# An attention and mixture-of-experts kernel: opening by halves and passes, output products of the last attention step in other banks, last stores on two queues

### What does this kernel compute?

```
x = x + attention(layernorm(x))        # 8 batches of 512 rows of 256, one head, q, k, v = x Wq^T, x Wk^T, x Wv^T
    score = softmax(q k^T) / 16 ; attention = score v
x = x + ffn(layernorm(x))              # 4096 rows
    shared = silu(xf Sg) * (xf Su) Sd                   # Sg, Su 256x256, Sd 256x256
    probs  = softmax(xf Wr) ; the best 2 of 16 experts   # Wr 256x16
    routed = sum over the two: p * (silu(xf Wg_e) * (xf Wu_e)) Wd_e   # 256x128, 256x128, 128x256
    ffn = routed + shared
```

### Which lines change?

In the opening, the statistics, the power and the shift of the first batch are made for its two halves separately; wqk is made in three passes (hi·hi, lo·hi, hi·lo), each of which starts when its halves are there; Q(0) is made in passes too and goes to banks 6 and 7; T1(0) comes ahead of the transposes of wv, and wv is loaded after the first copy. Eight of the 68 warming products are replaced by sixteen of half the width. In the last attention step, sixteen of the output products, which need only pT_hi of the first two blocks, are issued ahead of the router's product, and the step's output goes to banks 4 and 5 instead of 6 and 7. The banks of the first shared batches and of the last batch's logits change with it. GpSimd's subtraction for the last two experts is split: one half before the last power, the other between two scatters. The last four stores alternate between the queues of SyncE and ScalarE.

```diff
+        def q_banks(i):
+            return bank[6:8] if isinstance(i, int) and i == 0 else T1_BANKS
...
         def down_banks(b):
-            return bank[4:6] if b == EARLY - 1 else bank[6:8]
+            return bank[4:6] if b == 0 else bank[6:8]
...
-                at = [2, 4, 6, 2][FK * b + f]
+                at = [2, 6, 4, 2][FK * b + f]
...
+        def store_last_rows(eng, j):
+            eng.wait_ge(S["last_added"], j + 1)
+            eng.dma_start(out_v[ORDER[B - 1]][:, j * D:(j + 1) * D], res[B - 1][:, j, :]).then_inc(S["out_done"], 16)
...
-            for j in range(NT):
-                store_last_rows(j)
+            for j in range(0, NT, 2):
+                store_last_rows(sp, j)
...
                 for c in range(K * NT):
+                    if c == 3 and isinstance(i, int) and i == B - 2:
+                        lo_of_last_pair(1).then_inc(S["we_l"], 1)
...
-            def lo_of_last_pair():
+            def lo_of_last_pair(h):
                 hold("we_h", B)
-                g.tensor_tensor(we_lo[:, LAST_PAIR], we_raw[:, LAST_PAIR], we_hi[:, LAST_PAIR].bitcast(F32), ALU.subtract)\
-                    .then_inc(S["we_l"], 1)
+                cols = slice((E - 2 + h) * WROW, (E - 1 + h) * WROW)
+                return g.tensor_tensor(we_lo[:, cols], we_raw[:, cols], we_hi[:, cols].bitcast(F32), ALU.subtract)
...
                 if not below(i, B - 1):
-                    lo_of_last_pair()
+                    lo_of_last_pair(0)
                 scale_shift(i, 1)
...
+            hold("pm0_half", 1)
+            g.tensor_tensor(rstd[0][:, 0:NT // 2], var_eps[0][:, 0:NT // 2], minus_half[:, 0:NT // 2], ALU.pow)\
+                .then_inc(S["pm0_half"], 1)
             hold("pm0", 1)
-            g.tensor_tensor(rstd[0][:, :], var_eps[0][:, :], minus_half[:, :], ALU.pow).then_inc(S["pm0"], 2)
+            g.tensor_tensor(rstd[0][:, NT // 2:NT], var_eps[0][:, NT // 2:NT], minus_half[:, NT // 2:NT], ALU.pow)\
+                .then_inc(S["pm0"], 2)
...
-            a.dma_start(wv[:, :, :], wv_in.rearrange("(k p) e -> p k e", p=P)).then_inc(S["wv_in"], 16)
             act.wait_ge(S["w_in"], 16)
             hi(wq_hi[:, :, :], wq[:, :, :], "wqk_raw_hi")
+            a.dma_start(wv[:, :, :], wv_in.rearrange("(k p) e -> p k e", p=P)).then_inc(S["wv_in"], 16)
...
-            act.wait_ge(S["ln0"], 1)
+            act.wait_ge(S["ln0_half"], 1)
...
-            logitsT(B - 1, at=4)
+            logitsT(B - 1, at=6)
...
+            for j in range(1, NT, 2):
+                store_last_rows(act, j)
...
-            stats(0, 0)
-            hold("mv0", 1)
-            v_.tensor_scalar(var_eps[0][:, :], mean_var[0][:, :, 1], EPS, None, ALU.add).then_inc(S["pm0"], 1)
+            stats_of_half(first, "x0_in", "bn0_half", "mv0_half", "pm0_half")
+            stats_of_half(second, "x0b_in", "bn0", "mv0", "pm0")
             dve.wait_ge(S["wqk_raw_hi"], 1)
             lo(wq_lo[:, :, :], wq[:, :, :], wq_hi[:, :, :], "wqk_raw_lo")
+            dve.wait_ge(S["pm0_half"], 2)
+            shift_of_half(first, "ln0_half")
             dve.wait_ge(S["wqk_raw_hi"], 2)
             lo(wk_lo[:, :, :], wk[:, :, :], wk_hi[:, :, :], "wqk_raw_lo")
             dve.wait_ge(S["pm0"], 3)
-            v_.scalar_tensor_tensor(shift[0][:, :], mean_var[0][:, :, 0], -1.0, rstd[0][:, :], ALU.mult, ALU.mult)\
-                .then_inc(S["ln0"], 1)
+            shift_of_half(second, "ln0")
...
+            def wqk_pass(l, r, start=False, stop=False):
+                for m in range(DK):
+                    for k in range(DK):
+                        last = t_.matmul(bank[0][:, m * D:(m + 1) * D], l[:, k, m * P:(m + 1) * P], r[:, k, :],
+                                         start=(start and m == 0 and k == 0), stop=(stop and m == DK - 1 and k == DK - 1),
+                                         skip_group_check=True)
+                return last
+
+            def first_Q():
+                for k in range(DK):
+                    pe.wait_ge(S["xh"], k + 1)
...
+                    for m in range(DK):
+                        t_.matmul(q_banks(0)[m][:, :], wqk_hi[:, k, m * P:(m + 1) * P], xT_hi[:, k, :], start=(k == 0), stop=False)
+                pe.wait_ge(S["wqk_l"], 1)
+                for k in range(DK):
+                    for m in range(DK):
+                        t_.matmul(q_banks(0)[m][:, :], wqk_lo[:, k, m * P:(m + 1) * P], xT_hi[:, k, :], start=False, stop=False)
+                for m in range(DK):
+                    for k in range(DK):
+                        pe.wait_ge(S["xl"], k + 1)
+                        last = t_.matmul(q_banks(0)[m][:, :], wqk_hi[:, k, m * P:(m + 1) * P], xT_lo[:, k, :], start=False, stop=(k == DK - 1))
+                    last.then_inc(S["q_done"], 1)
...
-            for n in range(WARM):
+            for n in range(WARM - 8):
                 t_.matmul(bank[7][:, 0:P], ones[:, :], ones[:, :], start=True, stop=True)
+            for n in range(16):
+                at = n % 2 * P // 2
+                t_.matmul(bank[7][at:at + P // 2, 0:P], ones[:, 0:P // 2], ones[:, :], start=True, stop=True)
+            pe.wait_ge(S["wqk_raw_hi"], 2)
+            wqk_pass(wq_hi, wk_hi, start=True)
+            pe.wait_ge(S["wqk_raw_lo"], 1)
+            wqk_pass(wq_lo, wk_hi)
             pe.wait_ge(S["wqk_raw_lo"], 2)
...
+            wqk_pass(wq_hi, wk_lo, stop=True).then_inc(S["wqk_done"], 1)
...
+            pe.wait_ge(S["xn0_half"], 1)
+            T1(0)
             pe.wait_ge(S["wv_in"], 16)
...
-            pe.wait_ge(S["xn0_half"], 1)
-            T1(0)
-            pe.wait_ge(S["wqk_l"], 1)
-            Q(0)
+            first_Q()
             pe.wait_ge(S["wqk_l"], 2)
             V(0)
+            def last_outputs(i, par):
...
+                pe.wait_ge(S["rank_read"], i - 1)
+                pe.wait_ge(S["ptH"], NT * i + 2)
+                for n in range(NT):
+                    for m in range(2):
+                        outputs(n, m, [(pT_hi, v_hi), (pT_hi, v_lo)])
+                pe.wait_ge(S["ptL"], NT * i + 1)
+                logitsT(i - 1, [x2T_a, x2T_b][1 - par])
+                for n in range(NT):
+                    if n == 2:
+                        logits(i - 1)
...
+                    for m in range(2):
+                        outputs(n, m, [(pT_lo, v_hi)])
+                    for m in range(2, NT):
...
+                        last = outputs(n, m, [(pT_hi, v_hi), (pT_hi, v_lo), (pT_lo, v_hi)])
...
             d_gu(0, 0)
-            pe.wait_ge(S["rank_read"], B - 2)
+            pe.wait_ge(S["x2l"], DK * (B - 1))
             d_gu(0, 1)
...
-            logitsT(B - 1, x2T_c, at=4)
+            logitsT(B - 1, x2T_c, at=6)
...
-            logits(B - 1, at=5)
+            logits(B - 1, at=7)
```

More of the change, by code:

```diff
@@ L263, in block_kernel @@
         T1_BANKS = [bank[5], bank[4]]
-        names = """x0_in x0b_in x1_in x_in w_in wk_in wv_in xn0_half wr_in s_in raw01_in raw_in
+        def q_banks(i):
+            return bank[6:8] if isinstance(i, int) and i == 0 else T1_BANKS
+        names = """x0_in x0b_in x1_in x_in w_in wk_in wv_in xn0_half bn0_half mv0_half pm0_half ln0_half wr_in s_in raw01_in raw_in
             consts pool_step
@@ L505, in store_final @@
                 sp.dma_start(out_v[ORDER[b]], res[b].rearrange("p j d -> p (j d)")).then_inc(S["out_done"], 16)
-            def store_last_rows(j):
-                sp.wait_ge(S["last_added"], j + 1)
-                sp.dma_start(out_v[ORDER[B - 1]][:, j * D:(j + 1) * D], res[B - 1][:, j, :]).then_inc(S["out_done"], 16)
             sp.wait_ge(S["c_out0"], 32 * QUADS)
@@ L699, in q @@
                     act.wait_ge(S["q_done"], DK * i + m + 1)
-                    hi(q_hi[:, m, :], T1_BANKS[m][:, :], "qh")
+                    hi(q_hi[:, m, :], q_banks(i)[m][:, :], "qh")
             def v(i):
@@ L900, in stats @@
                 for j in range(NT):
-                    if k == 0 and j == NT // 2 and isinstance(i, int) and i == 0:
-                        dve.wait_ge(S["x0b_in"], 16)
                     last = v_.bn_stats(stat[k][:, j, :], x[:, bass.ds(i, 1), j, :].rearrange("p b d -> p (b d)"))
@@ L928, in q @@
                     dve.wait_ge(S["qh"], DK * i + m + 1)
-                    lo(q_lo[:, m, :], T1_BANKS[m][:, :], q_hi[:, m, :], "ql")
+                    lo(q_lo[:, m, :], q_banks(i)[m][:, :], q_hi[:, m, :], "ql")
             def v(i):
@@ L942, in residual @@
             def residual(i):
+                at = 6 if below(i, B - 1) else 4
                 dve.wait_ge(S["e_done"], NT * (i + 1))
@@ L953, in residual @@
                     row = x[:, bass.ds(i, 1), n, :].rearrange("p b d -> p (b d)")
-                    last = v_.scalar_tensor_tensor(row, bank[6 + n // 2][:, n % 2 * D:(n % 2 + 1) * D],
+                    last = v_.scalar_tensor_tensor(row, bank[at + n // 2][:, n % 2 * D:(n % 2 + 1) * D],
                                                    prob_scale[:, n:n + 1], row, ALU.mult, ALU.add)
```

(94 more changed lines are left out.)

### Where does the old version spend its time?

How to read it: one execution, slowest core, us unless ns; L and a number is a source line. 1 busy time by engine, 2 the same in 40 slices (tenths; PEclk the granted TensorE clock), 3 DMA queues, 4 the chain that set the end, 5 groups by cost and what they waited for, 6 DMA issues and landing times.

```text
span 377.0 us, 8724 instructions
## 1 busy us (share of the span) xinstructions
PE 367.0 (97%) x2688; PEld 337.0 (89%) x2689; DVE 266.6 (71%) x771; ACT 224.4 (60%) x466; POOL 225.4 (60%) x253
## 2 busy tenths in 40 slices
PE   8899999999999999999899999999999999999994
PEld 8789888898988889898778999999999999888884
DVE  4678697978979788876686965565565555347995
ACT  3683966839385693936555466766766766432230
POOL 3101515667667666755777656776676767719672
PEclk9999999999999999999999999999999999999998
DMA  8997991450716235673669679855655675769994
GB/s 260 393 296 212 290 394 75 158 210 28 294 45 265 98 140 224 248 287 101 242 198 329 207 250 288 268 169 180 185 164 178 207 231 201 281 237 417 414 391 172
DMA packets 44561, 86.93 MB, mean 231 GB/s; under 512 B 6633, under 2 KB 31342, under 8 KB 42736
## 3 DMA queue, kind: packets, MB, share of 16 engines
q1 hardware_dynamic: 36720, 68.28, 53.2%
q0 software_dynamic: 6864, 16.93, 11.9%
q10 hardware_dynamic: 944, 1.32, 1.1%
HBM read 48.19 MB, written 42.40 MB: 240 GB/s over the span
## 4 chain that ended last, share of the span: by engine, by line
PE 89%; DVE 6%; ACT 1%; issue 1%; DMA 1%; DVEq 0%; SPq 0%
PE bank L1286 72%; PE bank L1515 4%; PE bank L1293 3%; PE bank L1403 3%; PE bank L1541 2%; DMA x<-in_L_attn_x 1%; PE bank L1333 1%; PE bank L1335 1%; PE bank L1343 1%; DVE res_early L1246 1%; DVE cxT_lo L885 1%; DVE res_early L1105 1%; DVE res_late L1246 0%; PE bank L1355 0%; DVE pT_lo L885 0%
## 5 line engine op out<-in xcount | busy, mean ns | idle before, releaser
L642 POOL DMA_INDIRECT y_by_token<-cy,dest x79 | 77.8, 985 | 34.1 <-issue 18.7
L600 POOL DMA_INDIRECT rows_by_expert<-xn,slot x64 | 62.7, 980 | 22.9 <-issue 19.8
L679 ACT ACTIVATE xn<-x,shift,rstd 128x256 f32 (+1 forms) x58 | 30.2, 591 | 38.1 <-POOL shift L583 38.1
L1286 PE MATMUL bank<-we_hi,cxT_hi 128*128 (+1 forms) x158 | 46.2, 292 | 0.3 <-DVE cxT_lo L885 0.3
L1286 PE MATMUL bank<-we_hi,cxT_lo 128*128 (+1 forms) x158 | 44.5, 281 | 0.0
L1286 PE MATMUL bank<-we_lo,cxT_hi 128*128 (+1 forms) x158 | 44.4, 281 | 0.0
L1286 PE MATMUL bank<-v_hi,pT_hi 128*128 128x256 f32 x128 | 36.9, 288 | 0.0
L1286 PE MATMUL bank<-v_lo,pT_hi 128*128 128x256 f32 x128 | 36.2, 283 | 0.0
L1286 PE MATMUL bank<-v_hi,pT_lo 128*128 128x256 f32 x128 | 36.1, 282 | 0.0
L575 POOL TENSOR_SCALAR var_eps<-mean_var 128x4 f32<-128x4 f32 x14 | 3.2, 228 | 53.0 <-DVE mean_var L907 52.7
L885 DVE TENSOR_TENSOR chT_lo<-bank,chT_hi 128x512 fp32r<-128x512 f32 (+1 forms) x20 | 13.7, 684 | 27.9 <-ACT chT_hi L663 27.9
(11 more groups left out here) (244 smaller groups left out, 1201.5 us busy)
## 6 DMA issues: line engine op xcount, KB each, us to landing
cx<-rows_by_expert SPq DMA_DIRECT2D x80, 130.0 KB
y<-y_by_token SPq DMA_DIRECT2D x16, 512.0 KB, 10.9
we_hi_dram<-we_hi_part SPq DMA_DIRECT2D x7, 768.0 KB, 4.8
x_dram<-x SPq DMA_DIRECT2D x8, 512.0 KB, 2.8
x<-in_L_attn_x SPq DMA_DIRECT2D x7, 512.0 KB, 7.4
x2T_dram<-x2T_a SPq DMA_DIRECT2D x3, 1024.0 KB
we_hi<-we_hi_dram SPq DMA_DIRECT2D x1, 3072.0 KB, 10.9
rows_by_expert<-pads SPq DMA_DIRECT2D x1, 2080.0 KB
```

What stands on the lines that cost most here:

```text
L600: g.indirect_dma_start(rows_by_expert, bass.IndirectOffsetOnAxis(ap=slot[par][:, c:c + 1], axis=0), xn2[par][:, c % NT, :], None).then_inc ...
L642: g.indirect_dma_start(y_by_token, bass.IndirectOffsetOnAxis(ap=dest[m][:, s:s + 1], axis=0), cy[m % 2][:, s, :], None, bounds_check=2 * T ...
L679: last = a.activation(dst[:, j, 0:D], src, ACT.Identity, bias=shift[k][:, j:j + 1], scale=rstd[k][:, j:j + 1])
L1286: last = t_.matmul(dst, l, r, start=(n == 0), stop=(n == 3 * len(terms) - 1))
```

### What were the times without the change?

| | before |
|---|---|
| time, median of 3 runs | 379.1 us (378.7 to 379.35) |
| time of the profiled execution | 378.77 us |
| its span | 377.0 us |
| TensorE busy | 367.0 us, 97% |
| VectorE, ScalarE, GpSimd busy | 266.6, 224.4, 225.4 us |
| TensorE's share of the chain of waits | 89% |
| mean granted clock | 0.997 |

### Faster or slower?

Run time stayed within half a per cent, down by 0.49%.

The kernel with the change takes 376.53 us (median of 7 executions, 376.26 to 378.5) against 378.81 us before (7 executions, 378.67 to 379.35): a ratio of the means of 0.9951 with a 95% interval of 0.9934 to 0.9968 (0.994 by the medians), faster by about half a per cent. Five of its seven executions lie between 376.3 and 377.0, with a mean granted clock of 0.998 to 1.000, two at 378.2 and 378.5, with 0.995; this spread, which the seven executions of the kernel before don't show, is part of the story. The profiled execution took 376.44 us, with a span of 374.5 us, 2.5 us shorter than before.

What follows compares the result with a forecast made beforehand. TensorE was taken to bound the kernel, busy 97% of the span. Opening 1.1, last attention step 0.7 and stores 0.7 sum to 2.5 us, giving 376.6 us, 8 times in 10 between 375.3 and 378.3.

Steps and rivals of the forecast that it cites:

- The opening: Start of the kernel: Q at about 10.9 us instead of 12.08, a gain of about 1.1 us.
- rows that come sooner: Opening: half statistics bring the normalised rows about 0.5 us sooner, so T1 begins at about 9.5 us instead of 9.98.
- The step from T1 to Q(0): Opening: the 1.06 us wait for xT_lo's subtraction drops out; four wv transposes, half of 1.04 us, stand there instead.
- The last step: Last attention step: output products fill the 1.72 us wait before the router's product; logits 0.6 us sooner, 0.7 us gained.
- GpSimd's undivided subtraction: Last attention step: GpSimd's 3.52 us subtraction pressed on the power, and halving it would stop that; counted within 0.7 us.
- The stores: End of the kernel: with two queues instead of one, the last store's issue comes about 0.7 us sooner.
- The way to a slower end: Expert phase waits for GpSimd's second half-subtraction (1.76 us) among the seventh batch's scatters, opening's gain lost: 380.2 us; slower 0.06.
- the opening's gain carries through: After the opening: its gain of about 1.1 us should last, since TensorE's own work or chains starting from it follow.

Runs made afterwards that it cites:

- the step alone: Kernel before with only the last attention step's part of the change (sixteen output products ahead, other banks, GpSimd's subtraction halved): 378.23 us, ratio 0.9987.
- the opening alone: Kernel before with only the opening's part of the change (halves, passes, order of T1 and wv, warming products): 379.06 us, ratio 0.9997.

### Why the prediction came out right, and which of its terms were wrong

The change was forecast to bring 2.5 us, of which 1.1 us from the opening, 0.7 us from the last attention step and 0.7 us from the last stores. It brought 2.3 us (376.53 against 378.81 us). That the sum came so near is in part luck: one term was too small, one was nothing, and a loss that was not foreseen filled the difference. The time itself, forecast as 376.6 us, was met to 0.1 us also because the forecast counted from 379.1 us.

Main cause. The kernel is faster because TensorE, which works almost without a gap from the first Q to the last transposes of the expert phase, begins that work 1.84 us sooner (first product of Q(0) at 10.24 instead of 12.08 us) and loses 0.99 us less in the last attention step. Both together bring it 2.81 us sooner (318.48 instead of 321.29 us) to the end phase, in which the shared expert's last batches are made, the experts' rows added and the results stored. There VectorE's and GpSimd's additions hold each other up; with GpSimd's cut from 1024 to 16 columns, which leaves out most of the second expert's rows, the opening's part alone is worth 1.59 us and the whole change 2.62 us, and the executions of each kernel agree within 0.7 us. So the two parts add up, and they make the gain.

- The opening, forecast 1.1 us, gave 1.84 us in the trace. The forecast had T1 (the transposes of the first batch) wait for the normalised rows, and took 0.5 us from rows that come sooner. That step was wrong: in neither trace does TensorE stand idle ahead of T1. T1 comes when TensorE has done what stands before it, and it came 1.08 us sooner because wqk began at 7.36 instead of 8.01 us and because 0.44 us of transposes of wv were moved behind it. Making wqk in passes, which spares it the wait for the last lo half, had no price in the forecast. The sooner rows were needed (8.68 us; at the old 9.60 us they would have come after T1's new begin), but they did not set the time. No run tried these shares one by one.
- How far to trust the 1.84 us. How soon wqk begins varies with the new opening: in six traces it follows the warming products at 6.99 to 7.76 us, and these end sooner or later from one execution to the next; in four traces with the old opening it stands at 7.87 to 8.06 us, just behind the last lo half. Q(0) came at 10.12 to 10.62 us in the five of the six that make it in passes, and at 11.95 to 12.14 us in the four, so the opening's gain is known to some tenths of a microsecond.
- The step from T1 to Q(0) without the wait for the subtraction of xT_lo was right: 0.76 us were gained there. The forecast's two times (9.5 and 10.9 us) give 0.7 us, its terms only 0.54 us (1.06 us of wait less 0.52 us for four transposes of wv). With Q(0) made block by block again it began at 10.93 us, and the end phase 0.65 us later.
- The last step, forecast 0.7 us, gave 0.99 us in the trace of the whole change and 0.74 us of its own in that of the step alone. The chain was named rightly: the transposes of the last batch wait for VectorE's chain, which begins with the logits, and the logits came 0.52 us sooner within the step (forecast 0.6). But more than a little of the filled wait reached the end: TensorE's idle time fell by 1.44 us and 0.43 us of it came back at these transposes. What the logits don't explain came from ScalarE, which begins to normalise the rows 0.26 us sooner after the shift, and, together with the new opening only, from an idle time of VectorE that went (about 0.3 us, its cause not isolated).
- That GpSimd's undivided subtraction pressed on the power, the traces of the kernel before don't show: the power began 0.30 us after VectorE began the variance it needs (193.01 and 192.71 us), and the subtraction had ended 0.46 us before it. With the change it is 0.30 us as well. An undivided subtraction would, by this trace, have ended at 190.68 us (187.16 + 3.52), 0.25 us after the power began; no run tried that.
- The stores, forecast 0.7 us, gave nothing: with the last stores on two queues and nothing else changed the kernel took 378.86 against 378.80 us. The issues did come sooner (they ended 0.45 us after the last row was added, before the change 1.40 us), but the prediction took the last issue for the end. What ends the kernel is a megabyte that fills the DMA engines (share 1.01, 0.94, 0.77 in three microseconds), the same with one queue as with two, and it begins with the store of the batch before.
- The way to a slower end that was named (GpSimd's second half-subtraction holding up the expert phase) did not happen: the expert phase's first transposes came 2.82 us sooner (202.94 instead of 205.76 us) and its last 2.81 us.
- What was not foreseen: the end phase can take back up to 3 us. VectorE and GpSimd add 128x1024 tiles there at the same time, and whichever begins second is held until the first is done. With the opening alone VectorE came second in its last two large additions (3.24 and 2.82 us instead of 1.2), TensorE waited 2.80 us for the last batch behind them, its granted clock fell to 0.52, which cost about 1.5 us more, and the kernel took 379.06 us although it had entered the end phase 1.82 us sooner. The whole change, in its trace, came to the same place with VectorE first in one addition by 0.1 us, and lost only 0.3 us. What moves the start of each addition from one execution to the next was not isolated; GpSimd's are released by the landing of the gathered rows. The two executions of the whole change at 378.2 and 378.5 us have no trace here, but their mean granted clock is 0.995 against 0.998 to 1.000 in the other five, as in the traced executions in which TensorE waited (0.995 with 2.80 us for the opening alone, 0.995 with 2.36 us for the whole change with Q(0) block by block). That points to the same loss; it doesn't show it. Making GpSimd's seventh addition wait for VectorE's fifth, with the opening alone, did not bring the gain back: the kernel took 381.52 us, since GpSimd was then the last to finish.

The prediction assumed that the opening's gain carries through, since what follows is TensorE's own work or a chain that starts from it. That held up to the end phase. There the additions that are held take back a part that differs from kernel to kernel: of 1.82 us nothing was left with the opening alone, of 2.81 us the whole change kept 2.5 in its trace.

The Trainium skill states this lock in "SBUF — State Buffer", section "SBUF: two separate sides": VectorE operations with two SBUF inputs and GpSimd operations that read SBUF take one shared pair of ports for the whole instruction, and the second one blocks. The traces agree, in both directions: VectorE 1.21 us when first and 3.24 us when second, GpSimd 2.40 us alone and 3.37 us when second, and VectorE's operations with an operand in PSUM unchanged at 0.68 us.

### What carries over to other kernels?

A gain on the bounding engine is measured where the next phase begins, and then once more at the end: if the two differ, or the executions of the changed kernel spread more than before, look for two engines that hold each other up in the last phase before judging the part that was changed. Parts of a change timed alone can mislead for that reason (the opening alone gave nothing, the last step alone 0.6 us, the whole change 2.3 us); taking the suspected operations down to a few columns in all the kernels compared shows what the parts are worth. An operation that begins without idle time ahead of it did not wait for its input, even if that input came shortly before: what stands before it on its own engine sets its time. And an issue that comes sooner brings nothing where the transfers behind it already fill the DMA engines.

### What did the runs show of the hardware that was not expected?

- A held operation is shown as busy: VectorE's addition of 128x1024 has a duration of 1.21 to 3.35 us for the same work. A spread of durations within one form is the sign to look for.
- After 2.80 us without a product the granted clock was 0.52 between 370 and 372 us, and products of 256 columns followed each other at 0.21 us instead of 0.12; TensorE's wait cost more than its own length.
- GpSimd's power on 128x4 values took 1.04 to 1.05 us in fifteen of the sixteen places of the kernel before and 1.35 us in the opening, where a subtraction of VectorE ran beside it. Of the two powers on 128x2 values, the one without such a subtraction beside it took 0.73 us, the other 1.00 us. Whether the subtraction is the reason was not tried.
- The warming products with 128 stationary columns began 107 ns apart up to 5.56 us and 56 ns apart after that, although the granted clock is shown as 1.00 throughout. The step came at 4.8 to 7.2 us in the ten traces, which moves the end of the warming and, with the new opening, the begin of wqk. The sixteen with 64 columns, written in turn to the two halves of the partitions, began in pairs: 3 to 4 ns from the first to the second, a pair every 56 ns, so that two took the time of one. The change to them and the change back took 149 ns each.
